# The root from the variance on ScalarE, the factor on VectorE, in a chain of mini-batches

## The diff under test

ScalarE now takes the root of the variance itself (`sums[:, 3:4]`), ahead of the state's store, so `tiny[:, 1:2]` is the standard deviation and no longer its inverse. VectorE makes `zr` as z times the squared reciprocal of the variance, `w` as c times the root plus the centred gz, the factor as root times one sum plus another (a new instruction of 64x1 elements), and `cr` as `w` over the variance. ScalarE's factor is gone.

```diff
@@ -1356,16 +1356,11 @@
                 with act.Fori(0, NMB // (2 * QUAD)) as i:
                     for jj in range(2 * QUAD):
                         n = i * (2 * QUAD) + jj
+                        act.wait_ge(S["var_done"], n + 1)
+                        nc.scalar.activation(tiny[:, 1:2], sums[:, 3:4], ACT.Sqrt).then_inc(S["root_done"], 1)
                         act.wait_ge(S["z_ready"], n + 1)
                         act.wait_ge(S["w_stored"], n + 1)
                         store_state(n, jj)
-                        act.wait_ge(S["r2_done"], n + 1)
-                        nc.scalar.activation(tiny[:, 1:2], tiny[:, 0:1], ACT.Sqrt).then_inc(S["root_done"], 1)
-                        act.wait_ge(S["root_done"], n + 1)
-                        act.wait_ge(S["prod_done"], n + 1)
-                        act.wait_ge(S["prod2_done"], n + 1)
-                        nc.scalar.activation(tiny[:, 4:5], sums[:, 0:1], ACT.Identity, scale=tiny[:, 1:2],
-                                             bias=sums[:, 2:3]).then_inc(S["factor_done"], 1)
                         keep_zbar(n, jj)
                 keep_zbar(NMB, 0)
 
@@ -1445,15 +1440,19 @@
                         V.scalar_tensor_tensor(out=prod[:, 0:DH], in0=z, scalar=-1.0 / DH, in1=c, op0=ALU.mult, op1=ALU.mult,
                                                accum_out=sums[:, 2:3]).then_inc(S["prod_done"], 1)
                         dve.wait_ge(S["r2_done"], n + 1)
+                        V.tensor_scalar(zr, z, tiny[:, 0:1], tiny[:, 0:1], ALU.mult, ALU.mult).then_inc(S["zr_done"], 1)
+                        dve.wait_ge(S["root_done"], n + 1)
                         dve.wait_ge(S["gzc_done"], n + 1)
-                        V.tensor_scalar(w, gzc, tiny[:, 0:1], None, ALU.mult).then_inc(S["w_done"], 1)
-                        dve.wait_ge(S["root_done"], n + 1)
-                        V.tensor_scalar(zr, z, tiny[:, 0:1], tiny[:, 1:2], ALU.mult, ALU.mult).then_inc(S["zr_done"], 1)
+                        V.scalar_tensor_tensor(out=w, in0=c, scalar=tiny[:, 1:2], in1=gzc, op0=ALU.mult,
+                                               op1=ALU.add).then_inc(S["w_done"], 1)
+                        dve.wait_ge(S["prod_done"], n + 1)
+                        dve.wait_ge(S["prod2_done"], n + 1)
+                        V.tensor_scalar(tiny[:, 4:5], tiny[:, 1:2], sums[:, 2:3], sums[:, 0:1], ALU.mult,
+                                        ALU.add).then_inc(S["factor_done"], 1)
                         dve.wait_ge(S["w_done"], n + 1)
                         dve.wait_ge(S["w_stored"], n + 2)
                         cr = wb[jj % 2][0:RW, 1, 0:DH]
-                        V.scalar_tensor_tensor(out=cr, in0=c, scalar=tiny[:, 1:2], in1=w, op0=ALU.mult,
-                                               op1=ALU.add).then_inc(S["cr_done"], 1)
+                        V.tensor_scalar(cr, w, tiny[:, 0:1], None, ALU.mult).then_inc(S["cr_done"], 1)
                         dve.wait_ge(S["zr_done"], n + 1)
                         dve.wait_ge(S["factor_done"], n + 1)
                         V.tensor_scalar(z_part[jj % 2][0:RW, 0:DH], zr, tiny[:, 4:5], None, ALU.mult).then_inc(S["part_done"], 1)
```

## What the kernel has to compute

```python
def ln_l2_bwd(x, target, g, b, eps=1e-06):
    mu = x.mean(-1, keepdims=True)
    var = jnp.mean((x - mu) ** 2, -1, keepdims=True)
    std = jnp.sqrt(var + eps)
    xhat = (x - mu) / std
    gxh = (g * xhat + b - target) * g
    return (gxh - gxh.mean(-1, keepdims=True) - xhat * (gxh * xhat).mean(-1, keepdims=True)) / std

def step(carry, inp):
    W1c, b1c = carry
    xq, xk, xv, et = inp
    Z1 = xk @ W1c + b1c
    grad = ln_l2_bwd(Z1, xv - xk, gamma, beta)
    attn = jnp.tril(xq @ xk.transpose(0, 1, 3, 2))
    b1_bar = b1c - jnp.tril(et) @ grad
    Z1_bar = xq @ W1c - et * attn @ grad + b1_bar
    last_eta = et[:, :, -1, :, None]
    W1n = W1c - jnp.einsum('bhmd,bhme->bhde', last_eta * xk, grad)
    b1n = b1c - jnp.sum(last_eta * grad, -2, keepdims=True)
    out = xq + layer_norm(Z1_bar, gamma, beta)
    return ((W1n, b1n), out)
```

## Where the time went without the edit

| what | before |
|---|---|
| median of three runs | 1892.82 us |
| the profiled execution: its time / its span | 1893.18 / 1891.2 us |
| PE, DVE, ACT, POOL busy, whole span | 65%, 73%, 36%, 47% |
| PE, DVE, ACT, POOL busy, 1200 to 1300 us (inside the chain) | 78.37, 88.91, 38.31, 61.57 us of 100 |
| granted clock of TensorE in 1200 to 1300 us | 0.50 |
| one step: VectorE's copy of z (L1433) starts at | 1203.05, then 1205.25 us |
| VectorE's idle time before that second copy, and its releaser | 0.24 us, TensorE's matmul with z_part (L1323) |
| ScalarE's state store (L1344) in that step, and its idle time before | 1203.62 for 0.20 us, 1.27 us after TensorE's state matmul (L1332) |
| TensorE's first reader of that store (L1313), and its matmul with cr (L1320) | 1203.87, 1204.64 us |

### Profiler output for the unedited kernel

One profiled execution on the slowest core, in us unless ns is written; L12 is line 12 of the kernel. 1 busy time (PEld: TensorE's weight loads), 2 busy tenths in 40 slices (PEclk: granted clock), 3 DMA queues, 4 the chain that ended last, 5 costly groups with the idle time before them and its releaser, 6 DMA issues. The chain is left out here.

```text
span 1891.2 us, 30754 instructions
## 1 busy us (share of the span) xinstructions
PE 1228.4 (65%) x6915; PEld 732.3 (39%) x6920; DVE 1377.0 (73%) x6982; ACT 674.0 (36%) x1737; POOL 881.9 (47%) x1519
## 2 busy tenths in 40 slices
PE   2647966847878777856557777777777743544342
PEld 1113422312323232322246766767667642312121
DVE  3724443549899898944268888888888863499996
ACT  2412114564555546420313333333333330122322
POOL 1000000129999898950045656656656540025454
PEclk9958978858888979878755555555555556766665
DMA  2002200100000000010700000000000004100000
GB/s 59 1 2 56 66 21 22 33 26 1 0 1 0 1 1 0 1 60 0 98 1 0 0 0 0 0 0 0 0 0 0 0 1 45 21 2 5 6 5 7
DMA packets 73735, 25.66 MB, mean 14 GB/s; under 512 B 55508, under 2 KB 71878, under 8 KB 73206
## 3 DMA queue, kind: packets, MB, share of 16 engines
q1 hardware_dynamic: 73670, 25.00, 6.3%
HBM read 20.80 MB, written 4.19 MB: 13 GB/s over the span
## 5 line engine op out<-in xcount | busy, mean ns | idle before, releaser
L2052 DVE TENSOR_TENSOR_SCAN ls_st<-ls_a,ls_carry,ls_b_ps 128x512 f32<-128x512 f32 x192 | 234.2, 1260 | 25.2 <-ACT ls_a L1965 25.2
L1865 POOL TENSOR_TENSOR ls_qs<-ls_st,ls_qq 128x1024 f32<-128x1024 f32 x96 | 225.2, 2355 | 33.5 <-DVE ls_st L2052 17.9
L1904 PE MATMUL ls_y_ps<-ls_qs,ls_ident 128*128 128x512 f32 x384 | 187.2, 636 | 5.1 <-POOL ls_qs L1865 5.1
L1852 POOL TENSOR_TENSOR ls_a<-ls_sig,ls_nk 128x1024 f32<-128x1024 f32 x72 | 169.1, 2348 | 18.0 <-ACT ls_nk L1950 18.0
L1344 ACT ACTIVATE tc_wb<-tc_state_ps 128x34 f32<-128x34 f32 x257 | 51.1, 199 | 336.1 <-PE tc_state_ps L1332 323.5
L1332 PE MATMUL tc_state_ps<-tc_grad,tc_up 128*64 128x17 f32 x1024 | 164.0, 268 | 0.0
L1965 ACT ACTIVATE ls_a<-ls_a 128x1024 f32<-128x1024 f32 x96 | 100.9, 1055 | 156.8 <-POOL ls_a L1852 116.4
L1332 PEld LDWEIGHTS tc_state_ps<-tc_grad,tc_up 128*64 128x64 f32 x1024 | 153.6, 227 | 0.0
L1320 PE MATMUL tc_p_ps<-tc_wb,tc_ab 128*64 128x17 f32 x512 | 93.5, 263 | 74.2 <-DVE tc_wb L1455 72.5
L1313 PE MATMUL tc_p_ps<-tc_wb,tc_kq 128*64 128x17 f32 x1024 | 107.3, 277 | 30.1 <-ACT tc_wb L1344 30.1
L1904 PEld LDWEIGHTS ls_y_ps<-ls_qs,ls_ident 128*128 128x128 f32 x384 | 81.7, 214 | 113.0 <-issue 103.4
(11 more groups left out here) (432 smaller groups left out, 3623.8 us busy)
## 6 DMA issues: line engine op xcount, KB each, us to landing
moe_w<-in_moe_w SPq DMA_DIRECT2D x34, 192.0 KB, 2.4
turned_scratch<-tp_token SPq DMA_DIRECT2D x8, 256.0 KB, 2.3
l1t_rows<-turned_scratch SPq DMA_DIRECT2D x2, 1024.0 KB, 16.5
emb_ids_i<-in_ids SPq DMA_DIRECT2D x1, 1024.0 KB, 4.5
tp_cos<-in_cos SPq DMA_DIRECT2D x1, 1024.0 KB, 5.1
tp_sin<-in_sin SPq DMA_DIRECT2D x1, 1024.0 KB, 6.9
hidden_scratch<-tf_y SPq DMA_DIRECT2D x2, 512.0 KB, 8.8
tf_tokens<-hidden_scratch SPq DMA_DIRECT2D x2, 512.0 KB, 4.1
```

Of the source, the lines that this page charges most:

```text
L1852: nc.gpsimd.tensor_tensor(a_[p][:], wide(sig[k % 2][:]), nk2[:, 2 * p:2 * p + 2, :], ALU.mult).then_inc(S["pool_a_ready"], 1)
L1865: nc.gpsimd.tensor_tensor(qs[n % QS][:], st[n % ST][:], qq[:, 2 * p:2 * p + 2, :], ALU.mult).then_inc(S["qs_ready"], 1)
L1904: mm = nc.tensor.matmul(y_ps[:], ident[:], qs[n % QS][:, j, :], start=False, stop=(p == PAIRS_N - 1 and j == 1))
L2052: V.tensor_tensor_scan(st[n % ST][:, j, :], a_[p][:, j, :], b_ps[:, j, :], carry[:, k % NT, 2 * p + j:2 * p + j + 1], ALU.mult, ALU.add).t ...
```

## A guess before measuring

The prediction took VectorE's ordered instructions, up to z_part, to bound a loop of 256 steps. The later z_part gave plus 0.15 us a step (38 us), taken as 0.14 us x 256 = 36 us: 1929 us, range 1908 to 1944.

## Measured

Run time went up by 1.3%.

The changed kernel took 1917.63 us (median; 1916.81 to 1918.78) against 1893.27 us for the kernel before in the same comparison: ratio 1.0126, 95% interval 1.0108 to 1.0143. It is slower by 24.4 us.

A forecast was written before the change was run, and what follows sets the result against it.

The forecast's parts named there:

- The side: The whole kernel: slower by over 0.2%, chance 0.86; within 0.2% 0.05, faster by over 0.2% 0.09.
- the added instruction: The 64x1 factor on VectorE ahead of z_part: paid in each of 256 steps, starts 0.14 to 0.18 us after w.
- The start of zr: On VectorE in each step: zr placed at 1203.90, w 0.22 us later, z_part at about 1204.60 against 1204.45.
- An aside of the prediction: In each step: where completions rather than starts held the old order, plus 0.08 us is possible (20 us).
- the path through z_part: VectorE's chain from z times c to z_part's write; TensorE then adds z_part and the next step of 2.20 us begins.
- ScalarE's factor of 386 ns: Ahead of z_part: z_part waited for it, if at all, 0.03 to 0.04 us, all a quicker factor can return.
- The store behind the root: On ScalarE: the state's store moves behind the root, but the variance is there before the store's old start.
- The rival forecast: Cheap 64x1 instruction, z_part's waits say 0.12 us: step loses 0.04 us, about 1882 us; chance of faster 0.09.

## Afterwards

### Why the prediction was right on the side and too high in size

The kernel became slower by 24.4 us, 0.092 us in each of 256 steps, because zr (z times the squared reciprocal) was put ahead of w (c times the root plus gzc, the centred gz) on VectorE. cr reads w and cannot start until w is complete, 0.35 to 0.37 us after w's start, and TensorE's matmul with cr sets the end of the step. w starts 0.95 us into the step instead of 0.85, cr 1.30 instead of 1.22. With the factor back on ScalarE the kernel still took 1917.9 us; with w put ahead of zr as well, and the waits ahead of w as many as before, it took 1894.6 us, ratio 1.0008 (0.9999 to 1.0017) to the kernel before.

- **The side held, in part by luck.** The prediction was 1929 us, 36 us slower, with a range of 1908 to 1944; 1917.6 lies inside. That work ahead of TensorE's last operands is paid in every step was right: the chain's first to last step took 561.4 us before and 584.8 after. But the cost that the prediction charged, the added instruction, was not paid, and the one that was paid, the order of zr and w, it had at nothing.
- **The term that failed is the added instruction.** The prediction took VectorE for a queue in which each added instruction is paid, and charged the added 64x1 factor with about 0.15 us a step. Its duration of 0.26 us was estimated rightly, but it lies in the time in which cr waits for w anyway. Without it VectorE has as many instructions in a step as before the change, idles ahead of cr for 0.13 us a step, and the kernel takes the same 1917.9 us. Where another instruction already fills that time it is paid: added alone to the kernel before, it moved cr by 0.17 us and cost 40 us (ratio 1.0215).
- **The start of zr was read wrongly too.** The prediction let zr take w's old start, 0.85 us into the step, and summed on from there to z_part at 1.55. But a busy VectorE was not what had held w until then: w waited for gzc, which ended only 0.11 us ahead of it. zr needs only z and the reciprocal; it started at 0.74, 0.09 us after the product of z with c, where w had started 0.19 us after that product. From zr to z_part the sum came out (0.71 us, forecast 0.70), so zr's early start is why z_part came at 1.45 and not 1.55. zr's own hold of 0.21 us then pushed w by 0.10 us. An aside of the prediction, that completions rather than starts may have held the old order, for 0.08 us a step and 20 us, comes nearest; it did not say how the 0.08 arises, and the forecast did not use it.
- **z_part was not what set the step.** The prediction followed the path through z_part. Delayed by 0.06 us alone, with cr where it was, z_part left the step at 2.29 us and the kernel at 1917.1 us. TensorE adds cr first and z_part right behind; from 1100 to 1400 us its waits on VectorE are all for cr (131 times) and none for z_part. So ScalarE's factor of 386 ns, which only z_part and the gradient read, was not on the path either: before the change z_part followed cr by 0.18 us, and in the delayed run 0.21 us cost nothing. Taking that factor away could return nothing.
- **The store behind the root is harmless**, as the prediction had it: with the store ahead again the kernel took 1917.9 us.
- **The rival fell.** The rival forecast, 1882 us, wanted a cheap 64x1 instruction and long waits of z_part. The instruction was indeed free in its place, but z_part's waits were not on the path.

The Trainium skill, "VectorE: DVE Perf Modes", sections "The DRAIN you can't avoid" and "Rules for kernel authors", says that in a chain of VectorE operations the number of operations is what to reduce and that, in its measurement of eight copies, semaphores between them cost nothing extra. By it, the kernel without the added operation should have been the faster one. On the number of operations the runs agree in one place and differ in the other: the added operation cost 40 us in the kernel before, but removing it from each step of the changed kernel changed nothing (1917.9 against 1917.6 us). On semaphores they differ: moving one wait away from the path took the kernel's ratio to the one before from 1.0041 to 1.0008.

What stays open: of the 0.35 us between w and cr, w's own row is 0.22 us; how much of the rest belongs to w's destination in PSUM, the memory in which TensorE accumulates, was not tried. Why a third wait ahead of w costs time was not tried either.

### What to carry to other kernels

In a chain of small dependent operations on one engine, look for the distance between the start of a producer and of its reader, and compare it with the distance that two independent operations keep: the surplus is free room for other work, and the producer of the longest such pair belongs as early as its own operands allow. As the 64x1 instruction here, which cost 40 us in one place and nothing in another, an added instruction is priced by the room in which it lands, not by its duration, and an instruction that is ready early must not be put ahead of the one that the path needs. To find which of several operands sets the end, delay one by a little and see whether the step moves.

### What the runs showed of the hardware that was not expected

- cr, which reads w from PSUM, started 0.35 to 0.37 us after w, with nothing between them or with one operation that fits (the factor, zr); w started 0.32 to 0.33 us after gzc, which it reads from PSUM too, where two waits stood ahead of it. An operation that needed nothing of the one ahead started 0.13 to 0.15 us after it where that one had one column operand (gzc, w, z_part), and 0.18 to 0.22 us after it where it had two (zr, the added 64x1 instruction), even where the operation has a single element per partition.
- The profile shows such a wait badly: ahead of cr the idle time (0.13 us a step) has no releaser, and with the factor or zr in the gap there is no idle time at all.
- A semaphore wait that is already satisfied can still cost time on the path. With w ahead of zr, the wait for the reciprocal stood ahead of w although the reciprocal had ended 0.28 us before w's start: with these three waits ahead of w instead of two, w started 0.36 instead of 0.33 us after gzc, 0.03 us a step, and the kernel's ratio to the one before was 1.0041 instead of 1.0008.
